# Token mixing by neighbour differences in a one-block vision tower: one VectorE step a mix, and new orders on every engine

## What was changed

ScalarE's `own_part` goes. Once a group, the difference of each token and the one before it is written into `step_t` (by VectorE; the first token of each image is copied by ScalarE), and a mix is `xt + (m - 1) * step_t` in one VectorE pass over whole rows. The order of the transfers, the banks of PSUM, the engine of some scales and of some roundings, and the lists of all five engines are new as well.

```diff
-SCALED_BY_POOL = (0, 4, 8, 12, 15, 16)
+SCALED_BY_POOL = (0, 5, 6, 8, 9, 12, 14, 15, 16)
@@ SyncE, the transfers
             load_embed(1)
+            load_part(3)
             load_patches(1)
-            load_part(3)
+            load_down()
             load_patches(2)
             load_mixing()
-            load_down()
@@ shared by VectorE and GpSimd; called on VectorE alone
+        def steps_of_tokens(engine, seq, g):
+            ...
+            grid = lambda t: t[:, :, lo:hi].rearrange("p k (i t) -> p k i t", t=T)
+            engine.tensor_tensor(grid(step_t)[:, :, :, 1:T], grid(xt)[:, :, :, 1:T], grid(xt)[:, :, :, 0:T - 1],
+                                 ALU.subtract).then_inc(s_step[g], 1)
@@ ScalarE
-            def own_part(g, m):
+            def first_tokens(g):
             ...
-                for k in range(KC):
-                    nc.scalar.activation(mixed[:, m, k, lo:hi], xt[:, k, lo:hi], ACT.Copy,
-                                         scale=vec[:, m, k:k + 1]).then_inc(s_mix[g][m], 1)
+                nc.scalar.activation(step_t[:, :, lo:hi].rearrange("p k (i t) -> p k i t", t=T)[:, :, :, 0:1],
+                                     xt[:, :, lo:hi].rearrange("p k (i t) -> p k i t", t=T)[:, :, :, 0:1],
+                                     ACT.Copy).then_inc(s_step[g], 1)
@@ VectorE
             def mix(g, m):
                 dve.wait_ge(s_prep, 1)
+                dve.wait_ge(s_step[g], 2)
                 for k in range(KC):
-                    dve.wait_ge(s_mix[g][m], k + 1)
-                    own = mixed[:, m, k, lo:hi].rearrange("p (i t) -> p i t", t=T)[:, :, 1:T]
-                    prev = xt[:, k, lo:hi].rearrange("p (i t) -> p i t", t=T)[:, :, 0:T - 1]
-                    nc.vector.scalar_tensor_tensor(own, prev, one_minus[:, m, k:k + 1], own,
-                                                   ALU.mult, ALU.add).then_inc(s_mixed[g][m], 1)
+                    nc.vector.scalar_tensor_tensor(mixed[:, m, k, lo:hi], step_t[:, k, lo:hi], minus_one[:, m, k:k + 1],
+                                                   xt[:, k, lo:hi], ALU.mult, ALU.add).then_inc(s_mixed[g][m], 1)
```

VectorE's list in the region of part 1 and part 2 of the weights, and its end:

```diff
+            scaled(1)
-            scaled(1)
-            block_max(2)
-            round_fused(1)
-            block_scale(2)
-            back_fused(1)
             block_inverse(2)
             scaled(2)
+            round_fused(1)
+            others()
+            back_fused(1)
             magic(2)
...
+            back_fused(14)
             scaled(16)
-            back_fused(14)
+            dequant(14)
             round_fused(15)
-            dequant(14)
             back_fused(15)
+            round_fused(16)
+            dequant(15)
             result(0)
-            magic(16)
-            dequant(16)
+            back_fused(16)
             result(1)
             result(2)
```

More of the change, by code:

```diff
@@ L154, in build @@
         vec = sb("vec", [P, 7, KC])
-        one_minus = sb("one_minus", [P, 3, KC])
+        minus_one = sb("minus_one", [P, 3, KC])
         zero = sb("zero", [P, max(WIDTH)])
@@ L178, in build @@
         xt = sb("xt", [P, KC, TOK])
+        step_t = sb("step_t", [P, KC, TOK])
         mixed = sb("mixed", [P, 3, KC, TOK])
@@ L239, in build @@
         s_z = [sem(f"normed_ready{j}") for j in range(TILES)]
-        s_mix = [[sem(f"mix_own_part_ready{g}_{m}") for m in range(3)] for g in range(len(GROUPS))]
+        s_step = [sem(f"token_steps_ready{g}") for g in range(len(GROUPS))]
         s_mixed = [[sem(f"mixed_ready{g}_{m}") for m in range(3)] for g in range(len(GROUPS))]
@@ L337, in scale_of_blocks @@
                                  ALU.mult, ALU.max).then_inc(s_q[u], 1)
+        def steps_of_tokens(engine, seq, g):
+            lo, hi = SPAN[g]
+            for j in range(GROUPS[g][0], sum(GROUPS[g])):
+                bank, used = bank_of("zt", j)
+                seq.wait_ge(free[bank], used + 1)
+            grid = lambda t: t[:, :, lo:hi].rearrange("p k (i t) -> p k i t", t=T)
+            engine.tensor_tensor(grid(step_t)[:, :, :, 1:T], grid(xt)[:, :, :, 1:T], grid(xt)[:, :, :, 0:T - 1],
+                                 ALU.subtract).then_inc(s_step[g], 1)
         @block.gpsimd
@@ L397, in dequant, with step_p @@
                 scale_unit(nc.gpsimd, pool, u)
+            def step_p(g):
+                steps_of_tokens(nc.gpsimd, pool, g)
             def block_scale_p(u):
@@ L406, in _ @@
             back_by_m(0)
+            dequant(0)
             dequant(1)
-            dequant(0)
             ln1_small(0)
@@ L413, in _ @@
             dequant(2)
-            round_by_m(3)
             ln3_small(0)
-            block_scale_p(4)
             back_by_m(3)
+            block_scale_p(6)
+            block_scale_p(5)
             dequant(3)
-            round_by_m(6)
-            back_by_m(6)
             dequant(6)
             ln3_small(1)
-            back_by_m(4)
+            dequant(4)
             ln3_small(2)
+            block_scale_p(9)
             block_scale_p(8)
-            dequant(4)
+            round_by_m(5)
+            dequant(8)
             dequant(5)
[L428 to L431, removed]
+            block_scale_p(14)
+            dequant(9)
             block_scale_p(12)
-            back_by_m(9)
             round_by_m(10)
             back_by_m(10)
-            dequant(9)
-            dequant(10)
-            round_by_m(13)
             dequant(12)
+            dequant(11)
+            block_scale_p(15)
             block_scale_p(16)
-            block_scale_p(15)
             dequant(13)
-            dequant(15)
-            round_by_m(16)
-            back_by_m(16)
+            dequant(16)
         @block.scalar
@@ L597, in _ @@
             magnitude(0)
-            first_factors()
             magnitude(1)
             magnitude(2)
+            weights_full(0, 0)
             norm(0)
-            residual(0)
[L603 to L610, removed]
+            affine(0)
+            first_tokens(0)
+            magnitude(3)
+            weights_full(0, 1)
@@ L611, in _ @@
+            first_factors()
+            norm(1)
+            residual(1)
+            receptance(0)
+            residual(0)
             norm(2)
-            weights_full(0, 1)
             affine(1)
             affine(2)
-            own_part(1, 0)
+            first_tokens(1)
+            weights_full(1, 1)
+            residual(2)
             weights_full(1, 0)
[L617 to L621, removed]
@@ L622, in _ @@
             x_norm(0)
+            magnitude(4)
             receptance(1)
+            weights_full(2, 0)
             magnitude(6)
+            weights_full(2, 1)
             silu_table()
[L626 to L629, removed]
             x_out(0)
+            weights_full(3, 0)
             weights_full(3, 1)
             x_norm(1)
-            weights_full(3, 0)
             magnitude(5)
+            gate(0, 0)
@@ L635, in _ @@
             magnitude(7)
+            keep_residual(1)
             x_norm(2)
             gate(0, 1)
-            keep_residual(1)
-            gate(0, 0)
+            keep_residual(2)
             x_out(1)
-            keep_residual(2)
             gate(0, 2)
+            magnitude(9)
             magnitude(8)
+            gate(1, 2)
+            x_out(2)
             gate(1, 0)
-            magnitude(9)
+            keep_residual(0)
+            magnitude(10)
+            magnitude(11)
             gate(1, 1)
-            magnitude(11)
@@ L648, in _ @@
-            magnitude(10)
-            x_out(2)
-            gate(1, 2)
+            magnitude(12)
+            magnitude(14)
+            down_out(0)
+            h_out(0, 0)
+            down_out(2)
+            gate(2, 0)
+            down_out(1)
             gate(2, 1)
-            down_out(0)
-            magnitude(12)
-            down_out(1)
+            h_out(0, 1)
             magnitude(13)
-            h_out(0, 0)
-            gate(2, 0)
-            h_out(0, 1)
+            h_out(1, 0)
@@ L659, in _ @@
             h_out(0, 2)
-            down_out(2)
-            magnitude(14)
-            h_out(1, 0)
             magnitude(15)
@@ L737, in others @@
                 dve.wait_ge(s_vec, 16)
-                nc.vector.tensor_scalar(one_minus[:, :, :], vec[:, 0:3, :], -1.0, 1.0,
-                                        ALU.mult, ALU.add).then_inc(s_prep, 1)
+                nc.vector.tensor_scalar(minus_one[:, :, :], vec[:, 0:3, :], -1.0, None,
+                                        ALU.add).then_inc(s_prep, 1)
             def embed_stats(j):
@@ L759, in embed_variances, with step_d @@
                                                ALU.mult, ALU.add).then_inc(s_bn1[j], 1)
+            def step_d(g):
+                steps_of_tokens(nc.vector, dve, g)
             def mix(g, m):
@@ L847, in _ @@
             block_max(1)
+            magic(0)
             block_scale(1)
-            magic(0)
             block_inverse(1)
+            block_max(2)
+            block_scale(2)
```

(137 more changed lines are left out.)

## The computation

```python
h = patches @ W.T + b;  h = concat([cls, h]) + pos_enc           # 37 tokens an image, C = 256
xt = layernorm(layernorm(h)) * ln_w + ln_b
x_prev = pad(xt[:, :-1], one zero token in front)                # the token before, in each image
K = (xt * mk + x_prev * (1 - mk)) @ Wk.T
V = (xt * mv + x_prev * (1 - mv)) @ Wv.T
R = sigmoid((xt * mr + x_prev * (1 - mr)) @ Wr.T)
S = scan over tokens: state = state * decay + K
h = h + layernorm(h) + (R * (S * first + K) * V) @ Wo.T
x = layernorm(h)
# fp4_linear: weights and activations are quantized in blocks of 16:
#   scale = max|x| / 6; the nearest of 0 .5 1 1.5 2 3 4 6, with its sign, times scale
h = h + fp4_linear(silu(fp4_linear(x, w_gate)) * fp4_linear(x, w_up), w_down)
```

## The kernel as it stood

| | us |
|---|---|
| median of 3 runs (lowest, highest) | 64.97 (64.74, 65.19) |
| the profiled execution: time | 64.96 |
| its span on the slowest core, core 4 | 63.1 |
| TensorE matmuls busy | 54.3 (86%) |
| VectorE (DVE) busy | 50.3 (80%) |
| GpSimd (POOL) busy | 39.5 (63%) |
| ScalarE (ACT) busy | 36.7 (58%) |

### Profiler output for the unedited kernel

How to read it: one execution, slowest core, us unless ns; L and a number is a source line. 1 busy time by engine, 2 the same in 40 slices (tenths; PEclk the granted TensorE clock), 3 DMA queues, 4 the chain that set the end, 5 groups by cost and what they waited for, 6 DMA issues and landing times.

```text
span 63.1 us, 1047 instructions; the slowest of 8 cores (61.9 to 63.1 us)
## 1 busy us (share of the span) xinstructions
PE 54.3 (86%) x292; PEld 38.6 (61%) x292; DVE 50.3 (80%) x151; ACT 36.7 (58%) x90; POOL 39.5 (63%) x79
## 2 busy tenths in 40 slices
PE   0799949899989995989969799979999999999910
PEld 0799938668866793768765533434467278766800
DVE  0046699985999999999999999999999999894210
ACT  0745935014069989999089886793472956643100
POOL 5602068096699589838989998139989949516000
PEclk9999999999999999999999999999999999999999
DMA  0796999999983000000000000000000000002021
GB/s 0 167 197 171 329 253 260 319 333 366 320 302 145 7 10 5 5 5 0 0 0 0 0 0 0 0 0 0 0 0 0 10 0 0 0 0 72 5 74 42
DMA packets 2277, 5.36 MB, mean 85 GB/s; under 512 B 424, under 2 KB 992, under 8 KB 2144
## 3 DMA queue, kind: packets, MB, share of 16 engines
q1 hardware_dynamic: 2048, 5.26, 28.8%
q10 hardware_dynamic: 224, 0.04, 0.4%
HBM read 5.00 MB, written 0.30 MB: 84 GB/s over the span
## 4 chain that ended last, share of the span: by engine, by line
DVE 44%; PE 16%; ACT 10%; DMA 9%; POOL 8%; issue 7%; SPq 1%; DVEq 0%; ACTq 0%
DMA gu_nat<-in_w_gate_up 9%; DVE bank L686 5%; PE bank L1023 4%; DVE bank L696 4%; ACT q_abs L541 3%; DVE gu_nat L702 3%; PE bank L1044 3%; DVE q_abs L710 3%; DVE mixed L769 3%; DVE hid L702 3%; PE bank L1145 3%; DVE hid L832 3%; PE bank L1149 2%; DVE q_scale L336 2%; ACT xt L490 2%
## 5 line engine op out<-in xcount | busy, mean ns | idle before, releaser
L1088 PE MATMUL bank<-gu_full,x_full 128*111 128x512 f32 (+3 forms) x24 | 10.1, 563 | 0.5 <-ACT x_full L550 0.5
L997 PE MATMUL bank<-ident 128*128 128x128 f32 x42 | 7.2, 348 | 2.0 <-POOL cst L351 2.0
L1023 PE MATMUL bank<-w_t,patch_t 128*111 128x256 f32 (+2 forms) x36 | 8.4, 384 | 0.3 <-DMA patch_t<-in_patches 0.3
L997 PEld LDWEIGHTS bank<-ident 128*128 128x128 f32 x42 | 7.0, 261 | 2.1 <-POOL cst L351 2.0
L1088 PEld LDWEIGHTS bank<-gu_full,x_full 128*111 128x111 f32 (+1 forms) x24 | 4.1, 180 | 5.6 <-issue 4.3
L1044 PE MATMUL bank<-mixed,att_t 128*128 128x111 f32 (+1 forms) x48 | 7.2, 303 | 0.2 <-issue 0.2
L1044 PEld LDWEIGHTS bank<-mixed,att_t 128*128 128x128 f32 x48 | 6.6, 190 | 1.2 <-issue 1.1
L1023 PEld LDWEIGHTS bank<-w_t,patch_t 128*111 128x111 f32 (+2 forms) x36 | 5.8, 166 | 2.4 <-DMA patch_t<-in_patches 0.5
L329 POOL TENSOR_TENSOR gu_nat<-gu_nat,q_scale 128x768 f32<-128x768 f32 (+1 forms) x4 | 5.5, 1384 | 2.0 <-DVE gu_nat L729 1.9
L541 ACT ACTIVATE q_abs<-gu_nat 128x768 bf16<-128x768 f32 (+1 forms) x4 | 3.2, 789 | 5.5 <-DVE gu_nat L702 5.5
L1145 PE MATMUL bank<-dn_t,h_dqt 128*111 128x256 f32 (+3 forms) x24 | 6.1, 383 | 0.0
(11 more groups left out here) (106 smaller groups left out, 126.7 us busy)
## 6 DMA issues: line engine op xcount, KB each, us to landing
gu_nat<-in_w_gate_up SPq DMA_DIRECT2D x3, 384.0 KB, 6.4
att_t<-in_w_mix SPq DMA_DIRECT2D x1, 1024.0 KB, 13.3
w_t<-in_w_embed SPq DMA_DIRECT2D x2, 384.0 KB, 8.6
dn_nat<-in_w_down SPq DMA_DIRECT2D x1, 704.0 KB, 14.4
patch_t<-in_patches SPq DMA_DIRECT2D x1, 363.0 KB, 10.1
patch_t<-in_patches SPq DMA_DIRECT2D x1, 333.0 KB, 8.7
gu_nat<-in_w_gate_up SPq DMA_DIRECT2D x1, 256.0 KB, 3.2
patch_t<-in_patches SPq DMA_DIRECT2D x1, 192.0 KB, 10.5
```

What stands on the lines that cost most here:

```text
L997: nc.tensor.matmul(banks[bank][:, 0:P], ident[:, :], ident[:, :], start=True, stop=True)
L1023: last = nc.tensor.matmul(ps[0:n, 0:C], patch_t[:, at:at + n], w_t[:, c, :], start=False, stop=(c == FC - 1))
L1088: last = nc.tensor.matmul(both(ps[0:n, 0:2 * cn]), x_full[:, j, k, 0:n], both(gu_full[:, k, :])[:, :, c0:c0 + cn], start=(k == 0), stop=(k ...
```

## Timing with the edit

New time over old: 1.0369, so slower.

The changed kernel takes 67.55 us (median of 4 runs, 67.15 to 67.75) against 65.08 us (64.74 to 65.49) for the kernel before, run on the same chip: a ratio of 1.0369, 95% interval 1.0288 to 1.0450, or 2.4 us slower. The profiled execution took 67.15 us with a span of 65.3 us on core 1. The forecast was 65.8 us, range 64.6 to 67.0.

What follows compares the result with a forecast made beforehand. The prediction took VectorE to bound the kernel, busy 50.31 of 63.10 us. About 3.0 us more VectorE work less 2.2 us of waits gave +0.8 us, so 65.8 us, range 64.6 to 67.0.

Steps and rivals of the forecast that it cites:

- A mix stays one pass of about the same width: On VectorE, the new mix was taken to need one pass about as wide as before, adding no work of its own.
- The price of moving a pass between these engines: Rounding moved from GpSimd onto VectorE was charged by pass durations, such as 0.95 us for weight part 3.
- the add of weight part 3: Rounding pass that the new orders bring onto VectorE, counted as 0.95 us more work there.
- Work on VectorE, forecast 3.0 us more: Sum for VectorE of subtractions, part 3's add, fused passes and scalings, less three small block scales: about 3 us more.
- subtractions: Two new VectorE passes of 216 and 360 columns: about 0.9 us at most, some 0.8 us after overlap.
- fused passes: On VectorE, two replace a maximum in units 6 and 9, some 0.5 us each; unit 8 gives 0.25.
- Waits to be filled, forecast 2.2 us: VectorE's waits expected to go: 0.9 for ScalarE, 0.9 for GpSimd, about 0.4 in shorter ones; 2.2 us in all.
- The wait for the magnitude of part 2: VectorE's 0.9 us wait for ScalarE should go, since fused passes of part 1 now lie in front of it.
- The wait of 0.9 us for GpSimd near the end: VectorE's wait for GpSimd's rounding of the last unit, 0.9 us, should go along with that rounding.
- The net of 0.8 us: For the whole kernel, 3.0 us more VectorE work less 2.2 us of waits: 0.8 us slower.
- the way to the other side: Dependent steps lose gaps, VectorE passes run unstretched, last chain shortens, PE's tail starts earlier: 64.2 us; chance of faster 0.17.
- ScalarE's freed time: ScalarE loses twelve own-share steps, but it was said not to bound the kernel, so no gain was counted.

## Review

### Why the prediction was wrong

The direction was right, slower, but the time was 67.55 us where 65.8 was forecast, outside its range. The main cause of the measured 2.4 us is that VectorE and GpSimd held each other up where both read SBUF, twice on the path that sets the end. With one wait added on GpSimd and two neighbours swapped on VectorE, both of these meetings were gone, all of the work was left in, and the changed kernel took 65.84 us. Its ratio to the kernel before was 1.0131 where it had been 1.0369: 1.5 of the 2.4 us, at least 0.7 by the ends of the intervals. The remaining 0.85 us is of the size of the new mixing's price, 1.0 us when it was put into the old kernel alone.

- **"A mix stays one pass of about the same width": this is the step that failed, as the pass was priced like the old one whatever ran beside it.** The width was right, and five of the six passes of 185 columns took what they took before, about 0.40 us each. The sixth took 1.94 us. Both inputs of a mix lie in SBUF, and GpSimd's 1.64 us pass over part 3 of the weights, itself reading SBUF, began at 30.07 us, as the mix pass started. When GpSimd was made to wait for the last mix, the last pair of passes fell from 2.27 to 0.73 us and the kernel from 1.0369 to 1.0249 of before; these two intervals overlap, those with the swap added do not. With the old form of the mix in the new orders, the pair was as long (2.26 us), so the orders brought the two together.
- **The price of moving a pass between these engines was taken as its own duration.** For the add of weight part 3 that held in the changed kernel (0.93 us for 0.95), as it met nothing there. It need not: the same add moved from GpSimd to VectorE in the old kernel cost 3.4 us where it landed beside a GpSimd pass, and 0.7 us when GpSimd waited for it. Order decided this price more than size. The change moved or re-formed the rounding of eight units, and the forecast asked of none what GpSimd reads at that moment.
- **Work on VectorE, forecast 3.0 us more.** Measured busy time rose by 3.1 us, but with both edits in it is 52.2 us for 50.3, so 1.9 us more. The terms were near what they measured: subtractions of 0.35 and 0.52 us, fused passes of 0.4 to 0.5 us. Left out was that the old kernel had held passes too, which the change took away. One is a take-back of 192 columns, beside GpSimd's take-back of another unit:
```profile
47.60 0.82 DVE L729 SCALAR_TENSOR_TENSOR hid<-q_abs,hid 111x192 f32<-111x192 bf16 x1
```
```profile
47.48 0.72 POOL L323 TENSOR_TENSOR hid<-q_abs,hid 111x256 f32<-111x256 bf16 x1
```
The same pass takes 0.35 us in the changed kernel. Another is the last unit's small maximum of 96 columns, 0.49 us beside a GpSimd pass where one of 256 columns takes 0.21; its two fused passes of 0.25 us stood in no term of the forecast and cost nothing more. That the busy total matched the forecast was chance.
- **Waits to be filled, forecast 2.2 us.** The wait for the magnitude of part 2 went: VectorE is busy 2.80 of 3 us from 13 to 16 us, where it was 2.05. The wait of 0.9 us for GpSimd near the end went as well, but VectorE now waits for TensorE 1.5 and 0.8 us before the last two results, where it had waited 0.3 and 1.3. From the scaling of hidden unit 13 on, the chain of work that ended last runs 5.0 us through TensorE alone in the changed kernel, so a wait there on VectorE is no reserve. And 0.44 us of a new wait came at 40 us, behind GpSimd's norm step of one column that had been held to 1.48 us; with the swap it was gone, and the ratio went from 1.0249 to 1.0131.
- **The net of 0.8 us.** With the meetings removed, 0.85 us remained. That it is so near is luck: 1.9 us of work came where 3.0 was forecast, and so only about 1.0 us of waits can have been filled where 2.2 was forecast.
- **"With GpSimd lightly loaded, passes run unstretched", the way to the other side.** GpSimd is less loaded (34.6 us for 39.5), yet the longest hold of all is in the changed kernel. The load says little; the overlap of one pair of passes says it.
- **ScalarE's freed time was given no value.** In the old orders that was right: with the new mixing alone ScalarE was busy 3.2 us less, and the kernel was slower by 1.0 us. In the new orders it was not: with ScalarE's twelve own-share steps put back they took 70.18 us, 1.0708 of before.

The Trainium skill, page "SBUF — State Buffer", section "Who interferes with whom", states that VectorE's second SBUF input comes through a read interface shared with GpSimd, that a VectorE instruction with two SBUF inputs therefore contends with a GpSimd instruction that reads SBUF, and that the shared ports are an exclusive lock. The traces agree: the mix stood 1.5 us and the add 1.3 us behind GpSimd passes, while a pass with one input in PSUM (0.89 us at 37.22) left the power step beside it at 0.57 us. The page also says that issue order decides who blocks. The recorded start times don't settle that: the power step is recorded as starting 0.19 us before VectorE's take-back (37.85 and 38.04) and still took 1.48 us.

What stays open: how the remaining 0.85 us splits between mixing and orders; why the swap gave 0.8 us where it took away a wait of 0.44; and why the new orders with the old mixing were as slow as 70.18 us beyond the waits and the clock named. The holds that the old kernel had were not taken out of it, so how fast it would be without them is not shown either.

### What to carry to other kernels

Before moving an elementwise pass between VectorE and GpSimd, or reordering either list, note for every VectorE pass whether both tensor inputs lie in SBUF, and lay GpSimd's SBUF-reading passes beside it in time. In these runs a meeting cost up to nearly the whole of the other engine's pass (1.5 us beside one of 1.64), and it was counted as busy time. A pass much longer than another of its form is the sign. The cure is a wait that delays the engine with slack, or a swap with a neighbour that has an input in PSUM; neither takes work away. And idle time of the busiest engine is a reserve only where the chain that ends last runs through that engine.

### What the runs showed of the hardware

- A VectorE pass with two SBUF inputs is held until the GpSimd pass beside it ends, and is recorded as busy: 1.94 us for a mix pass of 0.40, 2.27 us for an add of 0.95. GpSimd is held likewise: a power step of 1.48 us for about 0.55. Two inputs are not the only case: in the kernel before, the maximum of 96 columns (bf16, one tensor input) took 0.49 us at 56.65 beside a GpSimd pass from 56.48 to 57.10.
- With the held add in the old kernel, TensorE's granted clock on core 5 was 0.50 (1.2 of 2.4 GHz) from 28 to 30 us, after matmuls had been busy for 0.56 and 0.89 us of the two stretches of 2 us ahead, and it was back at 1.00 from 32 us on, after 2.00 and 1.83 us. With the add not held, the clock stayed at 1.00. So a single held VectorE pass also made matmuls slower some microseconds later, on six of the eight cores. It is not sure to happen: on core 3 no matmul was busy from 24 to 26 us, and its clock stayed at 1.00, as it did in the changed kernel with 1.01 us busy from 24 to 26 us and 1.71 us from 26 to 28. The Trainium skill, page "TensorE: Matmul & The Clock Gate", section "What's actually happening", gives 1.2 GHz as the clock of an idle TensorE; this trace agrees.
